# Eight slots in the loop's body in place of two, in a batch-pipelined graph kernel

## The edit

Six slots instead of four are written out in front. The loop then covers the same range up to slot 61, with eight slots in its body and 7 iterations, where it had two slots and 29 iterations. `early`, which tells a slot which waits of the first batches it leaves out, is held at 4 for the two added slots.

```diff
-    PEEL, LOOP_END = 4, B - 2
+    PEEL, LOOP_END, BODY = 6, B - 2, 8
...
             for t in range(PEEL):
-                slot(t, t // 2, t % 2, True, True, t >= 1, t >= 2, t)
-            with engine.Fori(PEEL // 2, LOOP_END // 2) as pair:
-                for p in range(2):
-                    slot(pair * 2 + p, pair, p, True, True, True, True, PEEL)
+                slot(t, t // 2, t % 2, True, True, t >= 1, t >= 2, min(t, 4))
+            with engine.Fori(0, (LOOP_END - PEEL) // BODY) as turn:
+                for s in range(PEEL, PEEL + BODY):
+                    slot(turn * BODY + s, turn * (BODY // 2) + s // 2, s % 2, True, True, True, True, 4)
             for t in range(LOOP_END, B + 2):
-                slot(t, t // 2, t % 2, t < B, t + 1 < B, t <= B, True, PEEL)
+                slot(t, t // 2, t % 2, t < B, t + 1 < B, t <= B, True, 4)
```

## The computation

```python
# layer 0: an MLP on every pair (i, j), normalized, then a sum weighted by adj
hi = x @ W1[:H];  hj = x @ W1[H:]
h = relu(hi[:, None, :] + hj[None, :, :] + b1)      # 128 x 128 x 128 for a batch
y = layernorm(h @ W2 + b2, gamma, beta)
x = layernorm(x + einsum('ij,ijh->ih', adj, y))
# layer 1: attention with additive scores
Wh = x @ W_w.T + W_b
e = exp((Wh @ a_w[:C])[:, None] + (Wh @ a_w[C:])[None, :] + a_b) * adj
x = layernorm(x + (e / e.sum(-1)) @ x)
```

## Where the time went without the edit

| | before |
|---|---|
| time, median of 3 runs | 2533.56 us (2532.02 to 2536.31) |
| the profiled execution's own time | 2531.95 us |
| its span | 2529.9 us |
| TensorE busy | 2416.6 us (96%) |
| ScalarE busy | 2233.7 us (88%) |
| VectorE busy | 2121.4 us (84%) |
| GpSimd busy | 2024.9 us (80%) |
| chain that ended last | PE 81%, ACT 9%, issue 6%, DVE 4% |
| instructions of the program | 182178 |
| DMA of instructions | 10.37 MB and 1.82 MB on two queues |

### Its profile

The page is one execution under the profiler, slowest core; times in us unless marked ns, Lnnn a source line. Parts: engine busy times, 40 slices in busy tenths (PEclk is TensorE's granted clock), DMA queues, the critical chain, the costliest instruction groups (busy, mean ns, idle before and its releaser), DMA issues.

```text
span 2529.9 us, 182178 instructions
## 1 busy us (share of the span) xinstructions
PE 2416.6 (96%) x73792; PEld 2115.5 (84%) x73792; DVE 2121.4 (84%) x17817; ACT 2233.7 (88%) x3841; POOL 2024.9 (80%) x1227
## 2 busy tenths in 40 slices
PE   8999999999999999999999999999999999999997
PEld 7888888888888888888888888888888888888885
DVE  7888888888888888888888888888888888888887
ACT  7998898888988989888898898988889888898896
POOL 8888887887887878878788787887888877888784
PEclk9999999999999999999999999999999999999999
DMA  0000000000000000000000000000000000000000
GB/s 22 11 10 15 15 10 15 10 15 15 10 15 10 16 15 10 15 11 14 15 10 15 12 14 15 10 16 15 10 15 10 15 15 10 16 14 11 15 8 12
DMA packets 48663, 33.51 MB, mean 13 GB/s; under 512 B 6208, under 2 KB 47808, under 8 KB 47808
## 3 DMA queue, kind: packets, MB, share of 16 engines
q1 hardware_dynamic: 46512, 21.12, 3.0%
q10 hardware_dynamic: 1296, 0.20, 0.0%
HBM read 17.11 MB, written 4.19 MB: 8 GB/s over the span
## 4 chain that ended last, share of the span: by engine, by line
PE 81%; ACT 9%; issue 6%; DVE 4%; POOL 0%; ACTq 0%; DMA 0%; DVEq 0%
PE y_ps L529 60%; PE agg_ps L574 16%; ACT h L288 4%; ACT y L270 3%; DVE squares L515 3%; PE prep_ps L529 2%; PE tail_ps L529 1%; ACT beta_part L328 1%; DVE q L515 1%; PE att_ps L529 1%; ACT ln_v L317 0%; POOL h L259 0%; ACTq L367 0%; DMA beta_rows<-in_L_gnn_beta_dram 0%; ACT rstd L322 0%
## 5 line engine op out<-in xcount | busy, mean ns | idle before, releaser
L259 POOL TENSOR_TENSOR h<-bT,aT 128x1024 f32<-128x1024 f32 x1024 | 1952.7, 1918 | 449.7 <-PE y_ps L529 429.4
L529 PEld LDWEIGHTS y_ps<-w_pair,h 128*32 128x32 f32 x65536 | 1897.4, 111 | 320.0 <-issue 205.5
L529 PE MATMUL y_ps<-w_pair,h 128*32 128x128 f32 x65536 | 2021.6, 275 | 92.4 <-issue 65.5
L515 DVE CUSTOM_DVE_ANT_0 squares<-y_ps,y 128x128 bf16<-128x128 f32 x8192 | 1849.6, 286 | 290.4 <-ACT y L270 283.4
L270 ACT ACTIVATE y<-y_ps 128x508 f32<-128x508 f32 x2048 | 1165.4, 596 | 257.3 <-PE y_ps L529 254.7
L288 ACT ACTIVATE h<-h 128x1024 f32<-128x1024 f32 x1024 | 1084.0, 1059 | 9.5 <-POOL h L259 9.5
L515 DVE DVE_READ_ACCUMULATOR2_ANT q<- 128x1 f32 x8192 | 680.2, 83 | 0.0
L574 PE MATMUL agg_ps<-y,wz 128*32 128x512 f32 x4096 | 568.5, 592 | 0.0
L574 PEld LDWEIGHTS agg_ps<-y,wz 128*32 128x32 f32 x4096 | 158.2, 110 | 2.8 <-issue 2.4
L433 DVE TENSOR_SCALAR tail_ps<-q,bnorm 128x128 f32<-128x128 f32 x64 | 22.7, 354 | 55.9 <-issue 54.5
L451 DVE SCALAR_TENSOR_TENSOR o_sb<-agg_ps,part,o_sb 128x128 f32<-128x128 f32 x192 | 66.6, 347 | 0.2
(11 more groups left out here) (90 smaller groups left out, 734.2 us busy)
## 6 DMA issues: line engine op xcount, KB each, us to landing
x_in<-in_x_dram SPq DMA_DIRECT2D x64, 64.0 KB, 2.3
adj_in<-in_adj_dram SPq DMA_DIRECT2D x64, 64.0 KB, 2.6
x_res<-in_x_dram SPq DMA_DIRECT2D x64, 64.0 KB, 2.1
adj_res<-in_adj_dram SPq DMA_DIRECT2D x64, 64.0 KB, 2.7
out_dram<-x_out SPq DMA_DIRECT2D x64, 64.0 KB, 2.2
w<-in_L_gnn_W_dram ACTq DMA_DIRECT2D x1, 64.0 KB, 2.3
w1a<-in_L_gnn_W_dram SPq DMA_DIRECT2D x1, 64.0 KB, 2.3
w1b<-in_L_gnn_W_dram SPq DMA_DIRECT2D x1, 64.0 KB, 2.3
```

Source lines behind the costliest of these rows:

```text
L259: nc.gpsimd.tensor_tensor(h[:, u % HRING].rearrange("k (r g) s -> k r g s", g=GROUPS), bT[:, p, :].unsqueeze(1).unsqueeze(1).broadcast_to( ...
L515: last = nc.vector.tensor_tensor_reduce(out=squares[:, k % YRING, n, :], in0=y_ps[k % YRING][:, n, :], in1=y[:, p, i, :], scale=1.0, scala ...
L529: last = nc.tensor.matmul(dst[cols], lhsT[:, cols], rhs, start=True, stop=True, tile_position=(0, g * GROUP))
```

## Expected

TensorE was taken to set the pace, busy 96% of the span. Removing 22 jumps at 4.43 us took 97.5 us from 2533.56 us, giving 2436 us; a few microseconds given back made 2440 us, range 2430 to 2458 us.

## Timing with the edit

Change in run time: -3.1%.

| | before | after |
|---|---|---|
| median | 2532.81 us (2532.02 to 2536.31, 4 runs) | 2455.8 us (2454.56 to 2461.4, 4 runs) |
| ratio after / before | | 0.9694, 95% interval 0.9682 to 0.9707 |
| span of the profiled execution | 2529.9 us | 2454.9 us |
| mean granted TensorE clock | 0.986 | 0.994 |

What follows compares the result with a forecast made beforehand.

Steps and rivals of the forecast that it cites:

- the time goes at the jump back: At the loop's jump TensorE stands 2.78 us and VectorE 1.87 us for instructions, all on the path that sets the end.
- VectorE's 1.87 us: VectorE's wait for instructions at the jump back, read like TensorE's 2.78 us as the body's head being fetched again.
- TensorE has no slack: In the loop TensorE, busy 96% of the span, cannot catch up, so all loss at a jump sets the end.
- one jump back costs 4.43 us: A loop iteration of two slots takes 78.85 us, two straight peeled slots 74.42 us; the jump is the difference.
- The sum of parts: At the jump, the waits for instructions and the time lost to lower clock around them were said to agree with 4.43 us.
- a clock of 0.92 over 3.3 us: Granted clock ahead of the 0.64 stretch behind the jump, counted among the parts agreeing with 4.43 us.
- The count of 22: Jumps removed from the loop: 22 of 29, as 29 iterations of two slots become 7 of eight.
- a few microseconds for dearer jumps: Given back because bodies are four times as long and ScalarE and GpSimd may have to fetch; 2436 us becomes 2440 us.
- 5 to 6 us each: What each of the 7 remaining jumps of the eight-slot loop may cost, against 4.43 us before.
- ScalarE and GpSimd, whose loops would have to be fetched: These engines show no instruction wait at the jump now, but may have to fetch with bodies four times as long.
- The strongest way to the other side: ScalarE's and GpSimd's streamed bodies compete with TensorE's: 2 us on each of 56 looped slots, 2548 us; slower: 0.02.

## Review

### Why the prediction was right on the direction and 16 us off in size

**What a jump costs, and on which path.** The prediction said that the time goes at the jump back, where TensorE and VectorE wait for instructions, and that it all lies on the path that sets the end. That was right. With no loop at all the kernel took 0.9583 of the time before, and TensorE's waits for instructions ahead of the pair products fell from 65.5 us to 0.7 us. With eight slots in the body and six jumps left, the slots take 36.5 us more than straight ones (each slot's time less 37.22 us, added up over 62 slots of the trace: the slot sum); with two slots in the body and 28 jumps they took 113.5 us more, and the difference, 77.0 us, is the measured gain of 77 us. This is the main cause: 22 taken jumps fewer, each of which stopped TensorE for some 3 us with low clock often behind it.

**The waits of the two engines.** The prediction put the loss on TensorE and read VectorE's 1.87 us as the same thing beside it. They are one loss only as long as both engines jump together. With eight slots in the loop of TensorE alone, and two in those of the other engines, the kernel took 0.9832 of the time before; with eight on all engines but TensorE it took 0.9997, and with eight on TensorE and VectorE 0.9683, which is all of the gain. At the jumps of VectorE alone a slot ran 1.7 us long, through the sums that free the product buffers. The prediction's "TensorE has no slack" was right and left this out; it made no difference, as the change lengthens both loops.

**The price of a jump before: mis-sized.** The term "one jump back costs 4.43 us" was read from a single iteration, one with low clock behind its jump. The mean of all 28 is 4.05 us. At 17 of them the clock then stood at its lower level for some 3.4 us (58 us in all), and these cost 4.5 us each; the 11 without it cost 3.4 us. Over 22 jumps the sampled price is 22 x 0.38 = 8 us too much. The sum of parts that seemed to confirm 4.43 us was taken at the next jump, and it counted a clock of 0.92 over 3.3 us in which TensorE worked 0.52 us: that cost next to nothing. The count of 22 was right, although 29 and 7 iterations have 28 and 6 ways back.

**The price of a jump after: mis-sized.** The prediction gave back a few microseconds for dearer jumps and put them at "5 to 6 us each", but added only 4 us, the low end of that. The slot sum is 36.5 us, which is 12 us more than 6 x 4.05 = 24.3 us: between 8 and 9 us of it at the jumps, which cost 5.5 us each, and the rest in slots away from them. The 8 us of this that were not given back and the 8 us above are the 16 us between 2440 and 2456 us; the range of 2430 to 2458 us held the time.

**Why they are dearer: the reason given explains little.** The prediction named ScalarE and GpSimd, whose loops would have to be fetched. They are: the second instruction queue went from 222 pieces to 278, and it needed 186 with their short loops kept. But with those loops kept short the slot sum was 33.6 us in place of 36.5 us, 3 us of the 12, which is within what two traces can differ by. A larger part, some 5 us, goes with TensorE's own fetches. At five of the six jumps one more piece of its code was being fetched when the piece of the loop's head was asked for; that one took 2.0 us, and the longest gap between starts of TensorE's matmuls was 4.1 us. At the sixth jump, with no other fetch, they were 1.25 us and 3.10 us, and that jump cost 4.3 us against 5.7 us in the mean of the five. In the kernel before, none of 28 jumps had the additional fetch. With 14 spare products in TensorE's setup, which moved its code, it was gone at all six jumps, the gaps were 3.06 us and the slot sum 26.4 us; the ratio of 0.9683 to the time before cannot be told from the 0.9694 without them, so the microseconds that this is worth stay open. Open too is what decides where such a fetch falls: in the kernel before a shift by 128 instructions left it where it was. And the low clock does not explain the rest: the slot behind a jump ran 1.6 to 2.1 us long at all six, though only three of them had low clock behind them.

**The strongest way to the other side** was that straight code on ScalarE and GpSimd competes with TensorE's and costs 2 us a slot. It did not happen: a slot inside the long body takes 37.22 us, and 37.31 us in the kernel without a loop.

On what was seen at the jump the Trainium skill, in "Runtime: NRT & Kernel Launch", section "Instruction fetch mechanics", says that each engine's code is streamed in blocks of 16 KiB, strictly in sequence, and that a taken branch to code outside what is held has to wait for a DMA. The trace agrees in the 16384 bytes of each fetch of TensorE's queue and in the wait at each of its jumps; on the second queue the pieces are 8192 bytes, and there the measurement decides. By that rule, the stop is met at each taken jump and not at the last iteration's end, and the trace agrees: the last slot of the loop takes 37.22 us, where one that ends with a jump takes 39.9 to 41.2 us.

### What to carry to other kernels

Where the trace shows that the bounding engine's loop is fetched again, each way back costs it a stop (here 3 to 4 us, and 1 to 2 us in the slot behind it), so count the jumps taken and multiply by the mean over all iterations, not by one that was looked at. Lengthen the loops of all engines that wait for instructions at the same place: half of them gave half of the gain, or none. Once few jumps are left, their price can vary by a third (here 4.3 to 5.7 us in one trace) with whether another fetch is under way, so two versions that differ by a few microseconds there should be compared at the jumps in the trace.

### What the runs showed of the hardware

- Next to the fetch of the loop's head, another fetch of TensorE's code can still be in flight, and the head's then takes 1.9 to 2.1 us in place of 1.1 us in the mean of a kernel (17 of 18 jumps in three kernels; with none in flight, 89 jumps in four others and one of these 18, the mean gap was 2.9 to 3.1 us in place of 3.9 to 4.2 us).
- A wait of 3 us for instructions was often followed by the lower clock level: in the loop, 58 us in all behind 17 of 28 jumps before, 17 us behind 3 of 6 after, none without jumps.
- ScalarE's and GpSimd's loops of two slots ran without a fetch. In six slots of the loop without a jump of TensorE or VectorE, the second queue moved 15 pieces of 8192 bytes with those two loops short and 22 with them long. Over the whole run that is 278 - 186 = 92 pieces, and some 3 us of time at most.
